# Layers 1 and 3 of a four-layer convolution network: two products moved to other engines, a new order of evictions and units, guards folded into bias and addend

**Trace summary.** The page is one execution under the profiler, slowest core; times in us unless marked ns, Lnnn a source line. Parts: engine busy times, 40 slices in busy tenths (PEclk is TensorE's granted clock), DMA queues, the critical chain, the costliest instruction groups (busy, mean ns, idle before and its releaser), DMA issues. The chain is left out here.

```text
span 1010.9 us, 12629 instructions; the slowest of 8 cores (1006.9 to 1010.9 us)
## 1 busy us (share of the span) xinstructions
PE 815.6 (81%) x4442; PEld 615.1 (61%) x4442; DVE 684.8 (68%) x1084; ACT 372.8 (37%) x586; POOL 383.9 (38%) x272
## 2 busy tenths in 40 slices
PE   0488898999684689999998774777679995888995
PEld 0377798999643567787776552335224442767982
DVE  2778639569237678889997457112889995599616
ACT  2488835761058654442331121000631111565000
POOL 0000000000000007888887644500488774697205
PEclk9989899999976799999999787999989998899788
DMA  8000000000261000000000004500611111200005
GB/s 185 0 1 1 1 1 1 1 1 1 65 134 64 1 0 1 1 1 1 1 0 1 1 1 72 93 1 1 224 43 42 44 43 41 106 1 2 1 2 166
DMA packets 38751, 33.97 MB, mean 34 GB/s; under 512 B 18753, under 2 KB 36385, under 8 KB 37058
## 3 DMA queue, kind: packets, MB, share of 16 engines
q1 hardware_dynamic: 36914, 32.69, 13.0%
q10 hardware_dynamic: 1776, 0.47, 0.3%
HBM read 24.76 MB, written 4.19 MB: 29 GB/s over the span
## 5 line engine op out<-in xcount | busy, mean ns | idle before, releaser
L1109 POOL TENSOR_TENSOR b_ACC<-b_ACC,b_PROD 128x1016 f32<-128x1016 f32 (+3 forms) x69 | 154.4, 2237 | 428.6 <-DVE b_PROD L1243 422.8
L321 ACT ACTIVATE a_D<-a_LINE,a_COORD 128x512 f32<-128x512 f32 x192 | 119.4, 711 | 48.4 <-PE a_P L389 31.5
L1083 PE MATMUL b_P<-b_G,b_W3P 128*128 128x512 f32 (+1 forms) x300 | 97.1, 406 | 10.5 <-DVE b_PROD L1243 5.3
L543 DVE TENSOR_SCALAR a_D<-a_D 128x1024 f32<-128x1024 f32 x96 | 66.6, 694 | 56.4 <-ACT a_D L321 56.4
L389 PEld LDWEIGHTS a_P<-a_D 128*128 128x128 f32 x768 | 92.3, 197 | 18.6 <-DVE a_D L543 14.9
L389 PE MATMUL a_P<-a_D 128*128 128x128 f32 x768 | 97.0, 284 | 6.5 <-DVE a_D L543 5.2
L406 PE MATMUL a_P<-lines,a_XT 128*128 128x128 f32 x768 | 90.0, 282 | 11.3 <-DVE lines L549 11.3
L406 PEld LDWEIGHTS a_P<-lines,a_XT 128*128 128x128 f32 x768 | 89.6, 198 | 12.4 <-issue 12.4
L1722 DVE TENSOR_TENSOR WP<-d_P,g_G 128x512 f32<-128x512 f32 x144 | 90.7, 684 | 4.3 <-PE d_P L1646 3.5
L1685 POOL TENSOR_TENSOR WP<-WP 128x512 f32<-128x512 f32 x64 | 80.7, 1273 | 20.0 <-DVE WP L1722 19.1
L1243 DVE SCALAR_TENSOR_TENSOR b_PROD<-b_P,b_b3m,lines 128x1016 f32<-128x1016 f32 (+5 forms) x51 | 62.0, 1215 | 35.4 <-PE b_P L1083 35.2
(11 more groups left out here) (319 smaller groups left out, 1397.6 us busy)
## 6 DMA issues: line engine op xcount, KB each, us to landing
WP<-in_w_pairs_dram SPq DMA_DIRECT2D x4, 2080.0 KB, 13.5
a_D<-in_x_dram SPq DMA_DIRECT2D x8, 512.0 KB, 14.1
lines<-in_x_dram SPq DMA_DIRECT2D x8, 512.0 KB, 14.5
lines<-lines SPq DMA_DIRECT2D x128, 32.0 KB, 3.4
out_dram<-lines SPq DMA_DIRECT2D x4, 1024.0 KB, 5.3
WP<-in_blocks_dram SPq DMA_DIRECT2D x12, 288.0 KB, 6.8
a_XT<-in_interp_dram SPq DMA_DIRECT2D x1, 768.0 KB, 6.7
b_ACC<-in_w_dram SPq DMA_DIRECT2D x1, 576.0 KB, 5.1
```

The lines of the kernel that those rows point to most:

```text
L321: ins = nc.scalar.activation(D[:, g % UN, m].rearrange("p r w -> p (r w)"), LINE[:, m].rearrange("p r w -> p (r w)"), ACT.Abs, bias=COORD[ ...
L543: v.tensor_scalar(flat(g), flat(g), 1.0, 1.0, ALU.min, ALU.subtract).then_inc(tents_ready, 1)
L1083: mm = nc.tensor.matmul(P[:, 2 + 2 * (s % 2) + u, 0:m * W], W3P[:, w, t, :], (G, GL)[g][:, r0 + TR * u:r0 + TR * u + m, 1:1 + W], start=i ...
L1109: nc.gpsimd.tensor_tensor(acc(p)[:, rr, cc], acc(p)[:, rr, cc], PROD[:, (depths[p] + i - 1) % NS, rr, cc], ALU.add).then_inc(added, 1)
```

**Starting point.**

| what | value |
|---|---|
| median of 3 executions (lowest to highest) | 1015.92 us (1011.16 to 1038.81) |
| profiled execution, its time | 1012.66 us |
| its span, slowest core | 1010.9 us |
| busy over the span | TensorE 81%, VectorE 68%, ScalarE 37%, GpSimd 38% |
| layer 1, from its first instruction to the last of its statistics | about 312 to 617 us |
| middle of layer 1, 400 to 500 us | TensorE 100.00 us, VectorE 92.67, GpSimd 84.68, ScalarE 34.71 |
| end of layer 1, 500 to 582 us | TensorE 70.27 us, VectorE 61.51, GpSimd 57.25 |
| front of layer 3, 872 to 935 us | VectorE 59.70 us, GpSimd 55.67, TensorE 55.46, ScalarE 42.43 |

**Computes.**

```python
# layer 1 (as the kernel computes it), on g = gn(x)
y   = conv3x3(g, w0) + b0
d   = depthwise3x3(y, w1)                     # "depth"
fil = conv1x1(d, w3) + b3m                    # nine filters per channel, one per tap t
z   = sum over taps t of fil[t] * shift(y, t) # "products", added up
x   = x + conv3x3(leaky_relu(z, 0.2), wf) + bf

# layer 3, on g = gn(x)
cos_part = dht2(x)
sin_part = dht2(jnp.flip(x, axis=(-2, -1)))
phase = jnp.arctan2(sin_part, cos_part)
out_dht = jnp.zeros((b, cout, s1, s2), dtype=x.dtype)
out_dht = out_dht.at[:, :, :m1, :m2].set(compl_mul2d(cos_part[:, :, :m1, :m2], weights1))
out_dht = out_dht.at[:, :, -m1:, :m2].set(compl_mul2d(cos_part[:, :, -m1:, :m2], weights2))
y = idht2(out_dht)
return y * jnp.cos(phase)
```

**Modification.** Layer 1: the last-row unit comes before the last unit of eight; the taps at places 4 and 7 of each unit of eight are taken out of PSUM by ScalarE (with the filter's bias) and multiplied by GpSimd in place; the plan lets the last convolution of a unit begin six steps after its end in place of four, and the leaky ReLU is asked for three steps after the end in place of one; ScalarE's evictions of the first tiles stand before the last pieces of its normalisation and before the copies of two weights; one sum of blocks goes behind the statistics. Layer 3: a tiny bias in the root and a tiny addend in the ratio replace the two guarded copies, VectorE makes the ratio in one pass out of PSUM, the cosine parts have four PSUM banks in place of two, and the rings have four buffers.

```diff
-    UNITS = [(TP * p, TP) for p in range(HR // TP)] + [(HR, 1)]
+    UNITS = [(TP * p, TP) for p in range(HR // TP)]
+    UNITS.insert(len(UNITS) - 1, (HR, 1))
...
-    FROM = 3
+    FROM = 5
+    LEAK = 3
+    MOVED = (4, 7)
...
+        def moved(s):
+            p, t = STEPS[s]
+            return UNITS[p][1] == TP and taps(p).index(t) in MOVED
...
+            def evict_filter(s):
+                p, t = STEPS[s]
+                i = PLAIN.index(s)
+                q, u = STEPS[PLAIN[i - NS]]
+                _, rr, cc = region(*UNITS[p], t)
+                act.wait_ge(fil_done, s + 1)
+                act.wait_ge(added, adds(q, taps(q).index(u)))
+                a(PROD[:, i % NS, rr, cc], rows(2 + 2 * (s % 2), UNITS[p][1])[:, rr, cc], ACT.Identity, bias=b3m[:, t:t + 1]
+                  ).then_inc(fil_evicted, 1)
...
             weight(0, W0, W0P)
-            for n in range(1, NPC):
-                exact(n)
-            weight(1, W3, W3P)
-            weight(2, WF, WFP)
+            exact(1)
+            exact(2)
             for m in range(ALONE):
                 evict(m)
+                if m < 2:
+                    exact(3 + m)
                 if m == 2:
                     tap0(0)
+                    weight(1, W3, W3P)
+                if m == 3:
+                    weight(2, WF, WFP)
...
+                if 0 <= s < len(STEPS) and moved(s):
+                    evict_filter(s)
                 for p in range(NU):
-                    if s == ends_at[p] + 1:
+                    if s == min(ends_at[p] + LEAK, len(plan)):
                         leaky(p)
...
-                    gate(pool, prod_ready, first + i + 1, passed)
+                    src, rr, cc = region(r0, n, t)
+                    part = PROD[:, (depths[p] + i - 1) % NS, rr, cc]
+                    if moved(first + i):
+                        gate(pool, fil_evicted, by_act(first + i), passed)
+                        nc.gpsimd.tensor_tensor(part, part, src, ALU.mult).then_inc(turned, 1)
+                        gate(pool, turned, by_act(first + i), passed)
+                    else:
+                        gate(pool, prod_ready, by_dve(first + i), passed)
...
             for s in range(len(STEPS)):
-                product(s)
+                if not moved(s):
+                    product(s)
                 late_work(s)
...
-            blocks(NT - 1)
             dve.wait_ge(out_ready, 2 * NT)
...
+            blocks(NT - 1)
             scale_shift(TT)
```

```diff
-UP = 2.0 ** 30
+UP = 2.0 ** 44
+TINY = 2.0 ** -100
+ROOT_TINY = 2.0 ** -50
...
-    NS = 3
+    NS = 4
+    COS = (2, 3, 6, 7)
...
             def root(i):
-                act.wait_ge(guarded, i + 1)
-                nc.scalar.activation(RT[:, i % NS], SC[:, i % NS], ACT.Sqrt).then_inc(root_ready, 1)
-
+                act.wait_ge(square_sums, i + 1)
+                if i >= NS:
+                    act.wait_ge(ratio_ready, i - NS + 1)
+                nc.scalar.activation(RT[:, i % NS], SS[:, i % NS], ACT.Sqrt, bias=tiny[:, 0:1]).then_inc(root_ready, 1)
...
-            def guard(i):
-                dve.wait_ge(square_sums, i + 1)
-
-                v.scalar_tensor_tensor(SC[:, i % NS], SS[:, i % NS], 0.0, SS[:, i % NS], ALU.is_equal, ALU.add).then_inc(guarded, 1)
-                v.scalar_tensor_tensor(group(GY, i), SS[:, i % NS], 0.0, P[:, 2 + i % 2, :], ALU.is_equal, ALU.add
-                                       ).then_inc(cos_read, 1)
-
-            def invert(i):
+            def ratio(i):
                 dve.wait_ge(root_ready, i + 1)
                 v.reciprocal(RT[:, i % NS], RT[:, i % NS]).then_inc(inverse_ready, 1)
+                dve.wait_ge(inverse_ready, i + 1)
+                dve.wait_ge(second_done, i + 1)
+
+                v.scalar_tensor_tensor(group(GY, i), P[:, COS[i % len(COS)], :], ROOT_TINY, RT[:, i % NS], ALU.add, ALU.mult
+                                       ).then_inc(ratio_ready, 1)
...
-            def ratio(i):
-                gate(pool, inverse_ready, i + 1, passed)
-                gate(pool, cos_read, i + 1, passed)
-                nc.gpsimd.tensor_tensor(group(GY, i), group(GY, i), RT[:, i % NS], ALU.mult).then_inc(ratio_ready, 1)
```

More of the change, by code:

```diff
@@ L784, in layer1 @@
         filtered = sem("filtered")
+        fil_evicted = sem("fil_evicted")
+        turned = sem("turned")
         convf_done = sem("convf_done")
@@ L800, in adds @@
         def adds(p, n):
-            cleared = (p > 0) + (p == 0 and n >= len(taps(0))) + (p == NU - 1 and n >= len(taps(p)))
-            return depths[p] + min(n, len(taps(p)) - 1) + cleared
+            edges = [q for q in range(p + 1) if UNITS[q][0] in (0, HR) and (q < p or n >= len(taps(p)))]
+            return depths[p] + min(n, len(taps(p)) - 1) + len(edges)
         LATE = [(p, n) for p in range(1, NU) for n in range(1, len(taps(p)) + 1)]
@@ L811, in feeds, with by_dve, by_act @@
         def feeds(c):
-            return (c + 1) // 2
+            return max(p for p in range(NU) if UNITS[p][0] <= TR * c + TR and UNITS[p][0] + UNITS[p][1] > TR * c)
+        def moved(s):
+            p, t = STEPS[s]
+            return UNITS[p][1] == TP and taps(p).index(t) in MOVED
+        def by_dve(s):
+            return sum(not moved(u) for u in range(s + 1))
+        def by_act(s):
+            return sum(moved(u) for u in range(s + 1))
         plan, tile_at = [[] for _ in STEPS] + [[]], {}
@@ L1077, in _ @@
                     gate(pe, b3_ready, 1, passed)
-                if s >= 2:
-                    gate(pe, prod_ready, s - 1, passed)
+                if s >= 2 and moved(s - 2):
+                    gate(pe, fil_evicted, by_act(s - 2), passed)
+                elif s >= 2:
+                    gate(pe, prod_ready, by_dve(s - 2), passed)
                 for u in range((n + TR - 1) // TR):
@@ L1107, in _ @@
                         gate(pool, added, adds(p, i - 1), passed)
-                    _, rr, cc = region(r0, n, t)
-                    nc.gpsimd.tensor_tensor(acc(p)[:, rr, cc], acc(p)[:, rr, cc], PROD[:, (depths[p] + i - 1) % NS, rr, cc], ALU.add
-                                            ).then_inc(added, 1)
+                    nc.gpsimd.tensor_tensor(acc(p)[:, rr, cc], acc(p)[:, rr, cc], part, ALU.add).then_inc(added, 1)
                     if i == 2 and p:
                         filtered_low(p - 1)
-                if p in (0, NU - 1):
+                if r0 in (0, HR):
                     gate(pool, added, adds(p, len(taps(p)) - 1), passed)
-                    edge = slice(0, 64) if p == 0 else slice(64, 128)
+                    edge = slice(0, 64) if r0 == 0 else slice(64, 128)
                     nc.gpsimd.memset(acc(p)[edge, 0, :], 0.0).then_inc(added, 1)
+                    gate(pool, added, adds(p, len(taps(p))), passed)
             filtered_low(NU - 1)
@@ L1206, in depth @@
                     dve.wait_ge(tap0_ready, p + 1)
-                    dve.wait_ge(conv0_ev, min(2 * p + 3, NT + 1))
+                    dve.wait_ge(conv0_ev, min((r0 + n) // TR, NT) + 1)
                 else:
@@ L1822, in layer3 @@
         RT = sb("RT", [128, NS, CG * W])
+        tiny = sb("tiny", [128, 1])
         cblk = sb("cblk", [128, 2, CG * W])
@@ L1843, in layer3 @@
         square_sums = sem("square_sums")
-        guarded = sem("guarded")
-        cos_read = sem("cos_read")
+        tiny_ready = sem("tiny_ready")
         root_ready = sem("root_ready")
@@ L1897, in second @@
                 if i >= 2:
-                    gate(pe, cos_read, i - 1, passed)
                     gate(pe, sin_sq, i - 1, passed)
+                if i >= len(COS):
+                    gate(pe, ratio_ready, i - len(COS) + 1, passed)
                 for s in range(2):
                     for c in range(CG):
-                        mm = nc.tensor.matmul(P[:, 2 + 2 * s + i % 2, c * W:c * W + W], T2[:, i % 2, c, s * W:s * W + W],
+                        mm = nc.tensor.matmul(P[:, 4 + i % 2 if s else COS[i % len(COS)], c * W:c * W + W], T2[:, i % 2, c, s * W:s * W + W],
                                               casup[:, s * W:s * W + W], start=True, stop=True)
@@ L1908, in sums @@
                 gate(pe, rows_ev, NG, passed)
+                gate(pe, first_ev, NG, passed)
                 for b in range(2):
@@ L1911, in sums @@
                         for n, row in enumerate((f, (-f) % NM)):
-                            mm = nc.tensor.matmul(P[:, 6 + b, 48 * f:48 * f + 48], T1[:, NM * b + row].rearrange("p s c -> p (s c)"),
+                            mm = nc.tensor.matmul(P[:, b, 48 * f:48 * f + 48], T1[:, NM * b + row].rearrange("p s c -> p (s c)"),
                                                   csum[:, n], start=n == 0, stop=n == 1)
@@ L1924, in mix @@
                 at = 2 * (NM * ((HM + 1) * b + f) + g)
-                mm = nc.tensor.matmul(P[0:C, 6 + b, 2 * m:2 * m + WIDE], WP[:, n, :], XMP[:, at:at + WIDE], start=True, stop=True)
```

(37 more changed lines are left out.)

**Effect.** Change in run time: +0.83%.

| | before | after |
|---|---|---|
| median | 1015.92 us (5 executions, 1011.16 to 1038.81) | 1021.82 us (5 executions, 1019.39 to 1023.17) |
| ratio after to before | 1 | 1.0083, 95% interval 1.0065 to 1.0101 |
| span of the profiled execution, slowest core | 1010.9 us | 1021.1 us |
| layer 0, to the first matmul of layer 1 | 312.1 us | 314.9 us |
| layer 1, to the reciprocal of its closing statistics | 304.7 us | 316.9 us |

Two executions of before were disturbed and are left out of the ratio, so it stands for about 8 us more on 1013. The last four lines are differences of start times on the slowest core of each trace. Layer 3 gave 8.6 us, layer 1 took 12.2, and layers 0 and 2, whose code is the same, took 6.6 on this pair of cores.

The account below looks back on a forecast made before the run. TensorE bounds layer 1's middle, the bound moving to GpSimd; VectorE bounds layer 3's front. Layer 1: -5 + 4 + 1, about 0; layer 3: -8; from an undisturbed 1013 us that gives 1005 us, range 995 to 1014.

Parts of the forecast that it names:

- who bounds layer 1, before and after: Layer 1's middle: TensorE bounds it before; with about 27.5 us per eight-row unit in place of 25, the bound moves to GpSimd.
- VectorE's relief: Layer 1: VectorE loses two products of nine per unit, which its neighbours don't need there.
- what GpSimd's added work costs over the layer: Layer 1: GpSimd's 218 us stretch becomes 222, about 210 of work plus 12 of waits, nearly without gaps: +4 us.
- Its sentence on the other side: Layer 1: GpSimd's waits and slower passes cost 3 us more per unit than counted, 24 over eight units, giving 1029 us.
- a miss on the fast side: End of layer 1: stalls shrink more than GpSimd grows; called more likely than the slow side; faster by over 2%: 0.14.
- the plan and the order of units: Layer 1's tail: three tiles stay behind the last low part, one sum of blocks less, more low-clock time: +1 us.
- the start: Start of layer 1: evictions ahead of the last exact parts remove TensorE's 8.37 us idle; counted as 5 us saved.
- layer 3: Layer 3: VectorE 4.0 us a group in place of 4.6, a group about 4.1; 7 us plus 1 from the reciprocal: -8.

**Why the prediction was wrong.**

The time was 1021.8 us; 1005 was predicted, with a range to 1014. The direction was missed too.

**The main cause of the measured outcome** is that two multiplications per unit were put on GpSimd, which had too little room for them. Given back to VectorE, with all else of the change kept, the kernel took 1001.0 us in place of 1021.8. Most of it is that work alone: with the two multiplications on GpSimd and nothing sent over ScalarE (VectorE makes all products, and GpSimd multiplies two of them by y once more) the kernel took 1018.2 us, and with ScalarE's evictions kept and GpSimd's multiplications left out it took 1003.3. In the changed kernel a unit of eight row pairs passed every 27.4 us in place of 25.3, GpSimd was busy 93.6 us of 100, and VectorE waited 17.6 us in 160 for GpSimd to free a buffer.

**Right: who bounds layer 1, before and after.** The prediction said that the bound would move from TensorE to GpSimd, with about 27.5 us per unit; 27.4 was measured. VectorE's relief bought nothing there, as it said: VectorE fell from 92.67 to 76.05 us of 100 and the layer got longer.

**Wrong: what GpSimd's added work costs over the layer.** This is the step that failed. The prediction had GpSimd's stretch in layer 1, from its first addition to its last eight-row low part (the pass that GpSimd makes once a unit, behind the leaky ReLU), grow from 218 to 222 us: 210 us of work, 12 of waits on itself, and "now nearly without gaps", so +4. It measured 238.3 us, +20.4. The work was sized well (GpSimd was busy for 209.1 us of the stretch), and so were the waits on itself (10.5 us). But 18.7 us of waits for other engines stayed, where none were counted: 10.8 for VectorE's products, 3.8 for ScalarE's evictions and 4.1 for ScalarE's leaky ReLU. The largest are 2.40 us for ScalarE's first eviction, 7.20 where the last-row unit ends and the first product of the next unit is not made yet, and 1.72 and 2.35 for the leaky ReLU that must follow the last addition. The prediction let the 46 us of gaps of before (218 - 172) absorb the new work. In the trace of before GpSimd waited 41.7 us for others, so the new work took up 23 of them and no more. The order of units is not the main reason, though the 7.20 us belong to it (7.88 with nothing moved): with the products moved and the old order the stretch took 234.2 us, with 16.3 us of waits for others (13.2 of them for ScalarE's evictions), and with the new order and nothing moved 219.9. Whether those evictions alone cost time in the old order was not run.

The prediction had the right number in hand and did not use it: it wrote 27.5 us per unit beside 25, which over seven or eight units makes 17 to 20 us, and then booked 4. A pace that is worse by 2 us in each of eight units costs eight times 2 us, unless units overlap elsewhere. Its sentence on the other side had 1029 us, but by another way: 3 us more per unit than the 27.5 it counted, which did not happen. And it called a miss on the fast side the more likely one.

**Wrong in part: the plan and the order of units.** The prediction gave them a tail of +1 us. From the end of the last eight-row low part to the closing statistics the changed kernel took 20.7 us and the kernel before 21.7, so the tail got 1 us shorter. As a whole the new order and plan are neutral in time with nothing moved (1001.0 us with them, 1001.2 without). With the products moved they cost 6 us more: 1016.4 us with the old order, 1021.8 with the new. Layer 1 took 316.8 to 319.3 us with the new order, by core, and 314.1 on six of eight cores with the old. From the sixth low part to the last one of eight rows the changed kernel needs 65.9 us (608.88 - 543.00), and 60.7 with the old order (603.34 - 542.66); the last unit now is a full one with ten slow passes, and TensorE waits 13.22 us for it. That this last unit is where the 6 us arise is read from the traces and was not tested by a kernel of its own.

**Right: the start.** 5 us were counted for ScalarE's evictions ahead of its last normalisations. Added to the kernel with the new layer 3, that order and the one sum of blocks behind the statistics were worth 5 to 6 us (1005.9 to 1001.2 us by the medians, 5.9 by the ratios).

**Right: layer 3.** 8 us were counted; the layer alone made the kernel 7 us faster (ratio 0.9928), and its span fell from 158.2 to 149.6 us. A group passes VectorE in 3.98 us, counted as 4.0. The pace of TensorE was counted as 4.1 us per group and is 3.68: it no longer waits for VectorE before its second transform, and the two transforms (1.95 and 1.97 us) overlap a little in the trace.

Where the miss lies, on the two cores whose traces are compared: the span grew by 10.2 us where 8 less were forecast. Layer 1 took 12.2 us more where nothing was forecast: 16.4 more than forecast in GpSimd's stretch, less 2.1 at the start (the first addition came 7.1 us earlier, 5 were counted) and 2 in the tail. The other 6.6 us stand in layers 0 and 2 (2.8 and 3.8), whose code is the same; layer 3 gave 0.6 more than forecast.

The Trainium skill, "GPSIMD Engine Reference", section "Elementwise — side-by-side cycle accounting", gives a GpSimd addition of two fp32 tiles about twice VectorE's time (1.96 at 2048 elements). The traces agree: 2.40 us for a multiplication of 128 x 1024 on GpSimd and 1.28 us for VectorE's pass that adds the bias and multiplies, 1.9 times. So a product that leaves VectorE frees 1.3 us there and takes 2.4 here. The Trainium skill, "GPSIMD Engine Reference", section "Engine selection", advises VectorE for elementwise work of two inputs; here the advice held, as nothing moved was the faster kernel by 21 us.

**What to carry to other kernels.**

Before work is moved to an engine off the critical path, divide its time per unit by the pace of the bound: GpSimd had 21.3 us of work in 25, so there was room for 3.7, and the two passes needed 4.8 and their waits. When that quotient passes one, the loss is about the excess times the number of units: 2.1 us times eight are 17 here, and with the products moved the stretch from GpSimd's first addition to its last eight-row low part grew by 17.4 us in the old order of units and by 18.4 in the new. The idle time of before at its start and end did not pay that back. A quotient under one is no safety either: with one product moved in place of two GpSimd had 23.7 us of work and 1.1 of waits on itself a unit, where 25.3 was the pace, was busy 90 us of 100, and the kernel took 1009.2 us, 8 more than with none. In that trace one late addition of GpSimd held ScalarE for 3.95 us, which works in order, and through it TensorE for 1.76 us, whose granted clock then was 0.83 for 10 us.

Relieving an engine that isn't the bound was worth nothing here: look at who ends the bound engine's waits first. To find which half of a two-engine move costs, keep one half and remove the other. When instead VectorE was given the two multiplications behind ScalarE's evictions, the kernel took 1018.1 us with GpSimd busy for only 79 us of 100: VectorE now waited for ScalarE, 7.1 us in two units, and the run decided nothing.

**What the runs showed of the hardware.**

GpSimd waited 0.18 us in most cases between an addition and the next one that depends on it, and 0.27 to 0.28 us between a multiplication and the addition that reads its result; over the changed kernel's stretch of eight units these waits on itself were 10.5 us, 1.3 a unit beyond its work. Its passes of 2.4 us were as long with VectorE busy for 76 us of 100 as for 93 (2385 ns and 2391 to 2394 ns), so in this stretch the load on VectorE did not slow it.

Layer 2, with the same instructions in all kernels, did not take the same time on all cores, of one execution too: before, 235.8 us on cores 1 and 7 and 239.0 on core 4; after, 238.5 on cores 1 and 7 and 239.4 on core 4; over all kernels 232.0 to 241.8. On core 1 its first convolution shows part of it, before and then after:

```profile
623.02 9.66 PE L1426 MATMUL c_P<-c_YP,WP 128*128 128x512 f32 x18 [9.49 <-DMA WP<-in_blocks_dram]
```

```profile
640.64 10.87 PE L1468 MATMUL c_P<-c_YP,WP 128*128 128x512 f32 x18 [9.99 <-DMA WP<-in_blocks_dram]
```

The granted clock was 0.69 in the first 20 us of layer 2 on this core before and 0.63 after, so the clock rose later there. Why a core takes the one time or the other was not tried. It moves a single core by 3 us between these two kernels, and the spans of layer 1 don't contain it.
